# A two-pass macaron block on eight cores: the last steps of half of the tokens placed in front of the last attention unit's products

**Profile.** One profiled execution on the slowest core, in us unless ns is written; L12 is line 12 of the kernel. 1 busy time (PEld: TensorE's weight loads), 2 busy tenths in 40 slices (PEclk: granted clock), 3 DMA queues, 4 the chain that ended last, 5 costly groups with the idle time before them and its releaser, 6 DMA issues.

```text
span 650.9 us, 9030 instructions; the slowest of 8 cores (639.6 to 650.9 us)
## 1 busy us (share of the span) xinstructions
PE 581.2 (89%) x3280; PEld 359.5 (55%) x3280; DVE 422.8 (65%) x1022; ACT 281.5 (43%) x608; POOL 252.7 (39%) x143
## 2 busy tenths in 40 slices
PE   1787989899798889998999999999999999996886
PEld 0434756667686665544455554565545553484552
DVE  4866788655553557888566876776966848267441
ACT  2525234321011112624564676555764678612642
POOL 0170440053360764603674645726665474300000
PEclk9968999999988987896799999999999998998777
DMA  8912054325138957997000690009600070000011
GB/s 180 297 58 65 7 147 123 129 65 180 63 97 216 197 154 168 195 174 159 18 0 2 149 224 17 1 1 234 155 1 2 8 237 0 3 0 2 0 65 64
DMA packets 56860, 62.75 MB, mean 96 GB/s; under 512 B 4304, under 2 KB 40144, under 8 KB 56752
## 3 DMA queue, kind: packets, MB, share of 16 engines
q1 hardware_dynamic: 56736, 61.79, 37.1%
q10 hardware_dynamic: 80, 0.39, 0.4%
HBM read 39.63 MB, written 22.64 MB: 96 GB/s over the span
## 4 chain that ended last, share of the span: by engine, by line
PE 69%; DVE 12%; ACT 8%; DMA 4%; SPq 3%; issue 3%; POOL 2%; ACTq 0%; POOLq 0%; DVEq 0%
PE ps L1092 12%; PE ps L1066 12%; PE ps L446 11%; PE ps L1109 11%; PE ps L1129 6%; PE ps L1710 3%; SPq L940 3%; PE ps L1074 2%; DMA f_x_sb<-in_x 2%; DMA q_t<-f_qk_parts 2%; PE ps L434 2%; DVE s_chunk_max L1194 2%; ACT s_probs L1167 2%; ACT s_hid L1790 2%; PE ps L1723 2%
## 5 line engine op out<-in xcount | busy, mean ns | idle before, releaser
L1167 ACT ACTIVATE s_probs<-ps 128x512 f32<-128x512 f32 (+3 forms) x384 | 161.6, 501 | 76.6 <-PE ps L1092 73.6
L1194 DVE TENSOR_REDUCE s_chunk_max<-ps 128x1 f32<-128x512 f32 x192 | 126.9, 683 | 38.2 <-PE ps L1066 38.0
L1034 POOL TENSOR_TENSOR s_sums<-s_probs 128x2048 f32<-128x2048 f32 (+1 forms) x26 | 111.4, 4283 | 81.8 <-ACT s_probs L1167 46.1
L1066 PE MATMUL ps<-s_k,s_q 96*128 96x512 f32 (+1 forms) x320 | 123.7, 442 | 5.4 <-ACT s_probs L1167 2.6
L446 PE MATMUL ps<-f_w_mm,f_xt 128*128 128x512 f32 x480 | 122.4, 410 | 3.5 <-DVE f_xt L594 3.5
L1092 PE MATMUL ps<-s_q,s_k 106*128 106x512 f32 (+3 forms) x384 | 121.1, 387 | 3.5 <-ACT s_probs L1167 2.6
L361 POOL TENSOR_TENSOR f_products<-f_qkv,f_rope 128x512 f32<-128x512 f32 x48 | 60.6, 1293 | 126.2 <-DVE f_qkv L624 122.8
L446 PEld LDWEIGHTS ps<-f_w_mm,f_xt 128*128 128x128 f32 x480 | 92.7, 196 | 25.8 <-DVE f_xt L594 5.1
L1191 DVE CUSTOM_DVE_ANT_0 ps<-ps,s_masks_bf 128x256 f32<-128x256 f32 (+1 forms) x128 | 70.8, 563 | 31.5 <-PE ps L1066 31.2
L1092 PEld LDWEIGHTS ps<-s_q,s_k 106*128 106x128 f32 x384 | 70.1, 195 | 37.2 <-ACT s_probs L1167 21.0
L1066 PEld LDWEIGHTS ps<-s_k,s_q 96*128 96x128 f32 x320 | 61.9, 201 | 51.6 <-ACT s_probs L1167 14.9
(11 more groups left out here) (98 smaller groups left out, 652.7 us busy)
## 6 DMA issues: line engine op xcount, KB each, us to landing
s_k<-k_t SPq DMA_DIRECT2D x21, 512.0 KB, 11.5
k_t<-f_qk_parts SPq DMA_DIRECT2D x32, 256.0 KB, 3.4
s_q<-q_t SPq DMA_DIRECT2D x21, 256.0 KB, 13.7
q_t<-f_qk_parts SPq DMA_DIRECT2D x16, 256.0 KB, 3.0
v_all<-f_qkv SPq DMA_DIRECT2D x4, 1024.0 KB, 5.0
s_v<-v_all SPq DMA_DIRECT2D x8, 512.0 KB, 14.0
f_x_sb<-in_x SPq DMA_DIRECT2D x3, 1024.0 KB, 8.0
f_qkv<-in_w_qkv SPq DMA_DIRECT2D x4, 768.0 KB, 13.8
```

Source lines behind the costliest of these rows:

```text
L1034: eng.tensor_tensor(out, source, probs[:, tile_at[x] % PROB_SLOTS, :, c0:], ALU.add)\
L1066: mm = pe.matmul(bank[:, 0:width], q_sb[a][0:3 * DH, h, row:row + P], k_sb[a][0:3 * DH, h, GTOK * c:GTOK * c + width], start=True, stop=True)
L1167: act.activation(probs[:, tile % PROB_SLOTS, h, c0:GTOK], ps[:, bank_of["st", hg, g, t, h], c0:GTOK], ACT.Exp)\
L1194: dve.tensor_reduce(largest, scores, AX_X, ALU.max).then_inc(max_free, 1)
```

**Starting point.**

| | before |
|---|---|
| time, median of 3 (lowest to highest) | 649.12 us (648.6 to 660.64) |
| profiled execution's own time | 652.59 us |
| its span, slowest core (all cores) | 650.9 us (639.6 to 650.9) |
| TensorE busy (matmul) | 581.2 us, 89% |
| VectorE, ScalarE, GpSimd busy | 422.8, 281.5, 252.7 us |
| mean granted TensorE clock, slowest core | 0.929 |

**Reference program.**

```python
# x: (4, 2048, 512), 16 heads of 32, causal
def _L0_attn_ref(x, Wqkv, bqkv, Wproj, bproj):
    qkv = x @ Wqkv.T + bqkv
    ...
    q = q * rope + _rotate(q) * (1.0 - rope)
    k = k * rope + _rotate(k) * (1.0 - rope)
    att = jnp.einsum('bhtd,bhsd->bhts', q, k) * (1.0 / math.sqrt(DH))
    att = jnp.where(causal, att, -jnp.inf)
    att = jax.nn.softmax(att, axis=-1)
    y = jnp.einsum('bhts,bhsd->bhtd', att, v)
    y = y.transpose(0, 2, 1, 3).reshape(b, t, d)
    return y @ Wproj.T + bproj

def _L0_ffn_ref(x, Win, bin_, W1, b1, W2, b2, Wout, bout):
    s = jnp.einsum('btd,dm->btm', x, Win) + bin_            # 512 -> 64
    h = jax.nn.relu(s[..., None] * W1 + b1)                 # 64 -> 64 x 16
    g = jnp.einsum('btmh,mh->btm', h, W2) + b2              # 64 x 16 -> 64
    out = jnp.einsum('btm,md->btd', g, Wout) + bout         # 64 -> 512
    return out

x = x + 0.5 * _L0_ffn_ref(_layernorm(x), ...)
x = x + _L0_attn_ref(_layernorm(x), ...)
x = x + 0.5 * _L0_ffn_ref(_layernorm(x), ...)
```

**Patch.** The model order now puts the streams of the final pieces ahead of the attention's main stream, where before they stood behind it. With that the model counts the projection of pieces 0 and 1, which sums over all four head groups, at its whole length, and a few of its times for the final steps are larger. The list of steps of pieces 2 and 3 still opens only with the last unit's result. No other line is changed; what each step computes is the same, and the order, the banks and the waits follow from the list.

```diff
-FINAL_TENSOR_TIME = {"early": 1.95, "proj": 0.65, "turn": 0.22, "inputs": 1.3, "hidden": 0.11, "inner": 0.92, "out": 0.87}
+FINAL_TENSOR_TIME = {"early": 2.1, "proj": 0.72, "turn": 0.24, "inputs": 1.4, "hidden": 0.13, "inner": 0.95, "out": 0.9}
...
             self.last_stage = True
             banks = final_banks(x)
             self.final_uses[banks] = self.final_uses.get(banks, 0) + 1
-            pe = self.matmul(kind, ready, FINAL_TENSOR_TIME[kind])
+            whole = kind == "proj" and x[1] < EARLY_FROM
+            pe = self.matmul(kind, ready, FINAL_TENSOR_TIME[kind] + (FINAL_TENSOR_TIME["early"] if whole else 0.0))
...
         behind = chunks < LEAD + PACE * n_chunks * done / whole
-        wish = ["rows"] + (["top", "main", "early"] + finals if behind else ["main", "early"] + finals + ["top"])
+        wish = ["rows"] + finals + (["top", "main", "early"] if behind else ["main", "early", "top"])
```

**Predicted.** TensorE was taken to bound the kernel where the change acts. 588.1 us plus 12.3 of work and 5 of stalls gave 605.4; 33 more ended the span near 639, or 637.5 us timed, range 629 to 647.

**After the run.** The kernel needs nearly the same time, 0.49% more.

| | before | after |
|---|---|---|
| time, median of 5 | 649.12 us | 652.35 us |
| ratio, 95% interval | | 1.0049 [1.0036, 1.0062] |
| profiled execution's own time | 652.59 us | 652.44 us |
| its span, slowest core | 650.9 us (core 2) | 650.7 us (core 6) |
| TensorE busy | 581.2 us | 574.6 us |

A forecast was written before the change was run, and what follows sets the result against it.

The forecast's parts named there:

- TensorE bounds the last unit's products and the drain is a chain of waits: Last unit's products: TensorE busy without a gap at full clock; end, about 588 to 651 us: four pieces' steps wait.
- The last projections start 12.3 us of work and 5 us of stalls later: Projections of pieces 2 and 3: start moves from 588.1 to about 605.4 us, behind two pieces' moved steps of 6.15 us each.
- the stall term: Among the last unit's score and value products: only 5 us of stalls on TensorE, ScalarE having some 40 us in 51.
- Four more table loads of 1.28 us: Square roots of pieces 0 and 1 now between exponentials on ScalarE: up to four more table loads of 1.28 us.
- Two chains need 33 us behind the last projections' start: End of the kernel: two chains left instead of four, projections through store taking 33 us, span ending near 639 us.
- The way to the other side that was named: Some thirty inserted steps each hold TensorE half a microsecond behind late exponentials: 15 us of stalls, 650 us; no separate chance.

**Why the prediction was wrong.**

Behind the attention's last row maximum come the score products of the last unit (the score stretch, to the last product with values or ones) and then the drain to the last matmul. Medians of eight cores: 40.4 + 78.3 = 118.7 us before, 78.9 + 43.7 = 122.4 us after. The time went from 649.12 to 652.35 us; 637.5 with a range of 629 to 647 was predicted. A chain here is the row of steps that wait for each other in one piece of 256 tokens.

**The main cause of the outcome.** The change has two parts, and they work against each other. The new order with the old table of times took 645.27 us, 3.5 us less than the kernel before beside it. The new times (each final step a little longer, the projection of pieces 0 and 1 at its whole length) cost 7.1 us on top. With them the model counts more time for the last unit, so piece 0's steps look ready after fewer of its score products; piece 0's inner and output products and piece 1's input product went in front of the unit's last products, and the rest of piece 1 right behind them, in front of the last projections. With these three kinds of product (and what waits for them) held back until the last unit was done, and the rest of the change kept, the kernel took 647.91 us, 4.4 of the 7.1 us: the score stretch was 3.4 us shorter, and the drain, with that work added, not longer (42.2 us against 43.7). In the drain TensorE has holes that this work can fill, such as the 6.0 us in front of the last turns; among the scores nearly every microsecond of it adds one. The 2 us or so that remain are most likely in the earlier steps, in waits and in matmuls at the low clock; what triggers these was not isolated.

This is not the whole distance to the 637.5 us. Of the 14.9 us between prediction and result the new times are 7.1; the other 7.8 stay with the new order alone. A wait of 3.4 us near the start of the moved steps, told of below, is in both kernels.

**"TensorE bounds the last unit's products and the drain is a chain of waits": right.** The drain fell from 78.3 to 43.7 us, as the idea wanted.

**"The last projections start 12.3 us of work and 5 us of stalls later": this step failed.** The prediction took 588.1 us of the kernel before for this start. Measured from the last row maximum (medians of the cores) that point was at 59.1 us, and the last projections after the change started at 89.1: 30 later, not 17.3. A little of it is the mark itself: what starts at 588.1 us is a projection of piece 1, while piece 3 is already projected and piece 2 follows at 605.7 us, and after the change six more projection matmuls are in front, 1.4 us. The rest is the stall term, which was mis-sized: 30 less 12.3 and 1.4 is some 16 us, against 5. The traces show three parts of it. (By the lengths below they come to 17.9 us, as the kernel before had 0.8 us of waiting in the same place, and medians do not add up exactly.)

The first is 3.6 us at the start of the moved steps, with the old table of times as well. The copy of piece 1's last operand stands in ScalarE's order ahead of the next exponentials and waits for a division that VectorE does late. ScalarE, slowest core after:

```profile
535.85 0.41 ACT L1759 CAST s_y_high<-s_y_den 128x256 fp32r<-128x256 f32 x1 [0.37 <-DVE s_y_den L1043]
538.48 0.41 ACT L1759 CAST s_y_high<-s_y_den 128x256 fp32r<-128x256 f32 x1 [2.23 <-DVE s_y_den L1043]
538.79 4.01 ACT L1167 ACTIVATE s_probs<-ps 128x512 f32<-128x512 f32 x8
```

and TensorE beside it, which stands for 3.40 us and then works at half speed (the same 16 products take 1.92 us elsewhere; the granted clock from 538.9 to 544.3 us was 0.50):

```profile
539.43 1.28 PE L1092 MATMUL ps<-s_q,s_k 106*128 106x512 f32 x2 [3.40 <-ACT s_probs L1167]
540.64 3.64 PE L1109 MATMUL ps<-s_probs,s_v 128*32 128x512 f32 x16
```

Before, the same point had a wait of 0.80 us, and the 16 products took 3.06 us; four exponentials stood between the two copies there.

The second is some 7 us in the later half of the score stretch: the stretch grew by 38.5 us for 19.1 us of projections (84 matmuls) and some 8.5 us of chain steps by the order's own table, 10.9 more than its work, of which 3.6 are told of. The waits are short, and the clock is low in between:

```profile
577.49 0.44 PE L1719 MATMUL ps<-s_ident,s_xn 128*128 128x128 f32 x2 [1.09 <-DVE s_xt L1855]
577.68 0.77 PE L1092 MATMUL ps<-s_q,s_k 106*128 106x384 f32 x3
578.94 2.78 PE L1724 MATMUL ps<-s_xt,s_win 128*128 128x256 f32 x12 [0.48 <-DVE s_xt L1855]
...
598.88 1.59 PE L1724 MATMUL ps<-s_xt,s_win 128*128 128x256 f32 x12
```

Twelve input products took 2.78 us at the first place, at a granted clock of 0.53, and 1.59 at the second, at 1.00. The 1.09 us are VectorE's: its sum of exponentials of 2.29 us stood ahead of the turn's second half.

The third is behind the last product of the unit. The sum of the prediction kept the 18.7 us of projections there, which worked at full clock while VectorE made the last operands. After the change these projections were used up, and on the slowest core 10.8 us of piece 1's rest stood there for 3.8 us of work by the order's own table, its hidden steps paced by ScalarE's 0.57 us each and its matmuls at a granted clock of 0.62. The prediction took the waits of pieces 0 and 1 as hidden among the scores; those of piece 1's last steps were not, and cost 7.0 us.

**"Four more table loads of 1.28 us": their number was right, and they cost nothing that shows here.** With the identity in place of the square root no table is loaded in the stage, and the kernel took 652.68 us, with the same waits at the same places. ScalarE had slack, as it waited 17.4 us for scores. The loads do cost once TensorE has less to fill with: with the products of pieces 2 and 3 with the first three head groups kept back behind the last unit, taking the square root out was worth 7.4 us (656.92 to 649.56). ScalarE's timeline, slowest core after:

```profile
560.33 1.28 ACT L1765 ACT_TABLE_LOAD   x1
561.62 0.20 ACT L1765 ACTIVATE s_std<-s_var_eps 128x2 f32<-128x2 f32 x1
561.84 1.28 ACT L1167 ACT_TABLE_LOAD   x1
563.14 0.60 ACT L1167 ACTIVATE s_probs<-ps 128x512 f32<-128x512 f32 x1
```

The way to the square root and back is 2.8 us, and no more. The Trainium skill, page "ScalarE: Activation LUTs", section "What ACT_TABLE_LOAD costs", gives 1283 ns for the load and some 1380 ns of draining with it; the trace agrees with the load, and has no such gap beside it here.

**"Two chains need 33 us behind the last projections' start": nearly right.** It took 36.1 us on the slowest core to the end of the span, 3 more. The wait for the sums, statistics and the first norm came out as foreseen, at 6.0 us:

```profile
618.51 0.40 PE L1711 MATMUL ps<-s_w_proj,s_y_low 128*128 128x512 f32 x1
624.90 1.09 PE L1719 MATMUL ps<-s_ident,s_xn 128*128 128x128 f32 x4 [5.99 <-DVE s_xn L1849]
```

Longer than in the sum were the projections (4.3 us against 2.7), the turns (4.9 against 3), the inner products (3.6 against 2.5) and the output with its last add (4.5 against 2.7); the hidden steps were shorter (6.8 against 9.3). The granted clock from 614.6 us to the end was 0.78.

**The way to the other side that was named** (each inserted step holds TensorE for half a microsecond behind late exponentials, 15 us in all, 650 us) had the size about right: some 16 us of stalls and 652.35 us. That is in part luck, as the mechanism was another. There was no half microsecond at each step and no cost of the table loads, but one copy that waited for VectorE and held up the exponentials behind it, a few short waits with matmuls at the low clock, and a last stretch left without cover.

**What to carry to other kernels.**

Work moved from a drain into a full stretch costs about its whole length there, or more (19.1 us of projections lengthened the stretch by 25), and gives back only what the drain's critical chain loses (20). Move the steps that the chain waits for, and stop where the drain can do the rest in its holes: here the order with the chains up to piece 0's hidden steps gained 3.5 us, and a few more steps of the same chains lost most of that and more. A change of order and a change of the costs that the order is made with should be measured apart. The new times are nearer to the trace (the whole projection of 128 tokens, 12 matmuls, takes 2.7 us, for which the new table counts 2.82 and the old one 0.65), and they gave the worse order. That the model lacks waits and the clock is a possible reason, which no run here tests.

**What the runs showed of the hardware.**

The length of TensorE's waits alone does not tell the clock behind them. In the changed kernel waits of 1.09 and 0.48 us, with 1 us of work between them, were followed by twelve products that took 2.78 us, and the granted clock of the stretches from 574.7 to 593.6 us was 0.84 and 0.80. With the old table of times a single wait of 1.58 us in front of the same twelve products was followed by 1.61 us for them, and the clock stayed at 1.00. And in the kernel with the late steps held back, cores with the same order of instructions and the same waits differed by 2.3 us in the score stretch, of which 1.29 is one group of sixteen products, 2.79 us at a clock of 0.51 on one core and 1.50 us at 1.00 on another. What decides between the two was not found.

A load of ScalarE's function table took 1283 ns, and going to the square root and back 2.8 us in all, with no further gap around it.
